# Start and end of a graph layer: 22 dummy products, interleaved score products, first loads on two queues, last squares moved

### Which function is being tuned?

```python
Xw = X @ Wv + bv
sj = Xw @ aw[:d, 0]
si = Xw @ aw[d:, 0]
e = leaky_relu(sj[:, None, :] + si[:, :, None] + ab[0], 0.2)
alpha = A * exp(e)
transition = alpha / (sum(alpha, -1, keepdims=True) + 1e-12)
H = 0; Xk = X
for k in range(3):
    H = H + Xk @ Wk[k] + bk[k]
    Xk = transition @ Xk
x = layernorm(x + relu(H))
```

### Which lines change?

The dummy products become 22 instead of 16. The eight score instructions (four products, two instructions each in the trace) no longer stand in one block before the wide products of the second weight matrix, but one product behind each of these. The first half of the first graph's features and Wv are loaded by ScalarE's queue instead of SyncE's. At the end the squares of the last graph's first two blocks come ahead of the second normalisation of the graph before it.

```diff
--- before.py
+++ after.py
@@ -35,7 +35,7 @@
 ROWSUM_EPS = 1e-12
 LN_EPS = 1e-5
 PAR = 2
-WARM_UP = 16
+WARM_UP = 22
 SQUARE = 32
 
 
@@ -220,10 +220,8 @@
             def load_w(k, cols, loaded):
                 sp.dma_start(w_raw[:, :, cols], Wk[k].rearrange("(k p) n -> p k n", p=P)).then_inc(loaded, 16)
 
-            sp.dma_start(xT_in[0][:, :, 0:HALF], xT_of[0, 0][:, :, 0:HALF]).then_inc(x0_loaded, 16)
             load_w(1, slice(0, D), w1_loaded)
             load_w(2, slice(D, WA), w2_loaded)
-            sp.dma_start(wvT[:, :, :], WvT).then_inc(v_loaded, 16)
             load_w(0, slice(WA, WA + D), w_loaded)
             sp.dma_start(xT_in[0][:, :, HALF:N], xT_of[0, 0][:, :, HALF:N]).then_inc(xT_loaded[0], 16)
             sp.wait_ge(zeroed, 1)
@@ -451,30 +449,29 @@
             first_blocks = [(b, k, slice(b * P, (b + 1) * P)) for b in ALL[:2] for k in range(KB)]
             w1, w2 = slice(0, D), slice(D, WA)
 
-            def first_high(cols, starts):
-                for b, k, rows in first_blocks:
-                    nc.tensor.matmul(ps_a[:, b, cols], xT_hi[0][:, k, rows], w_hi[:, k, cols], start=starts and k == 0,
-                                     stop=False)
-
-            def first_low(cols):
-                for b, k, rows in first_blocks:
-                    nc.tensor.matmul(ps_a[:, b, cols], xT_lo[0][:, k, rows], w_hi[:, k, cols], start=False, stop=False)
+            def score_product(n):
+
+                k, e = n // KB, n % KB
+                end = nc.tensor.matmul(ps_b[:, 1, 2 * k:2 * k + 2], wvT[:, e, k * P:(k + 1) * P], a_bv_sb[:, e, 0:2],
+                                       start=e == 0, stop=e == KB - 1)
+                if n == KB * KB - 1:
+                    end.then_inc(score_done, 1)
 
             pe.wait_ge(w1_hi_ready, 1)
             pe.wait_ge(xh_ready, 2)
-            first_high(w1, True)
+            for b, k, rows in first_blocks:
+                nc.tensor.matmul(ps_a[:, b, w1], xT_hi[0][:, k, rows], w_hi[:, k, w1], start=k == 0, stop=False)
             pe.wait_ge(x_split, 2)
-            first_low(w1)
+            for b, k, rows in first_blocks:
+                nc.tensor.matmul(ps_a[:, b, w1], xT_lo[0][:, k, rows], w_hi[:, k, w1], start=False, stop=False)
+            pe.wait_ge(w2_hi_ready, 1)
             pe.wait_ge(a_loaded, 16)
             pe.wait_ge(v_loaded, 16)
-            for k in range(KB):
-                for e in range(KB):
-                    end = nc.tensor.matmul(ps_b[:, 1, 2 * k:2 * k + 2], wvT[:, e, k * P:(k + 1) * P],
-                                           a_bv_sb[:, e, 0:2], start=e == 0, stop=e == KB - 1)
-            end.then_inc(score_done, 1)
-            pe.wait_ge(w2_hi_ready, 1)
-            first_high(w2, False)
-            first_low(w2)
+            for n, (b, k, rows) in enumerate(first_blocks):
+                nc.tensor.matmul(ps_a[:, b, w2], xT_hi[0][:, k, rows], w_hi[:, k, w2], start=False, stop=False)
+                score_product(n)
+            for b, k, rows in first_blocks:
+                nc.tensor.matmul(ps_a[:, b, w2], xT_lo[0][:, k, rows], w_hi[:, k, w2], start=False, stop=False)
             pe.wait_ge(w12_ready, 2)
             for b, k, rows in first_blocks:
                 end = nc.tensor.matmul(ps_a[:, b, :], xT_hi[0][:, k, rows], w_lo[:, k, 0:WA], start=False,
@@ -611,7 +608,9 @@
                 act.wait_ge(res_ready, done(g4, 4))
                 act.dma_start(out_of[q, u], res[u][:, :, :].rearrange("p b d -> p (b d)")).then_inc(stored[u], 16)
 
+            act.dma_start(xT_in[0][:, :, 0:HALF], xT_of[0, 0][:, :, 0:HALF]).then_inc(x0_loaded, 16)
             act.dma_start(a_bv_sb[:, :, :], a_bv).then_inc(a_loaded, 16)
+            act.dma_start(wvT[:, :, :], WvT).then_inc(v_loaded, 16)
             act.wait_ge(ident_ready, 1)
             nc.scalar.activation(warm[:, :], ident[:, 0:1], ACT.Exp)
             act.wait_ge(x0_loaded, 16)
@@ -698,12 +697,12 @@
             v_high(LOOPED + 4, 1, 1)
             normalise(LOOPED, 0, 0)
             deviations(LOOPED, 0, 1)
-            normalise(LOOPED, 0, 1)
             act.wait_ge(mean_done, 4 * G - 2)
             act.wait_ge(stored[1], 16 * LAST)
             for b in range(2):
                 nc.scalar.activation(res[1][:, b, :], y[1][:, b, :], ACT.Square, bias=last_minus_mean[:, b:b + 1],
                                      accum_out=dev_sum[:, b:b + 1]).then_inc(dev_done, 1)
+            normalise(LOOPED, 0, 1)
             act.wait_ge(norm_ready, 4 * G - 2)
             for b in range(2):
                 nc.scalar.activation(res[1][:, b, :], y[1][:, b, :], ACT.Identity, bias=last_shift[:, b:b + 1],
```

### Where does the old version spend its time?

How to read it: one execution, slowest core, us unless ns; L and a number is a source line. 1 busy time by engine, 2 the same in 40 slices (tenths; PEclk the granted TensorE clock), 3 DMA queues, 4 the chain that set the end, 5 groups by cost and what they waited for, 6 DMA issues and landing times.

```text
span 338.6 us, 7169 instructions
## 1 busy us (share of the span) xinstructions
PE 329.4 (97%) x2342; PEld 311.2 (92%) x2342; DVE 262.2 (77%) x623; ACT 213.5 (63%) x479; POOL 72.1 (21%) x139
## 2 busy tenths in 40 slices
PE   7999999999999999999999999999999999999991
PEld 7989999989999998999999899999989999898991
DVE  2476888969787796868879697886969789695974
ACT  3474638566585766659477574948657485765853
POOL 1202030402213031220402222040222204021232
PEclk9999999999999999999999999999999999999997
DMA  6816523443524254362335435154543414203013
GB/s 222 336 55 202 204 52 124 185 146 135 206 105 133 104 186 155 124 212 71 143 132 186 155 124 193 55 173 137 184 157 124 166 61 185 85 34 123 1 66 125
DMA packets 13488, 47.12 MB, mean 139 GB/s; under 512 B 1823, under 2 KB 3362, under 8 KB 11426
## 3 DMA queue, kind: packets, MB, share of 16 engines
q1 hardware_dynamic: 11170, 39.36, 34.4%
q10 hardware_dynamic: 2304, 7.61, 5.7%
HBM read 38.54 MB, written 8.42 MB: 139 GB/s over the span
## 4 chain that ended last, share of the span: by engine, by line
PE 93%; ACT 1%; POOL 1%; DMA 1%; issue 1%; DVE 1%; POOLq 0%; SPq 0%; DVEq 0%; ACTq 0%
PE ps_u L423 9%; PE ps_a L374 9%; PE ps_a L375 9%; PE ps_a L373 9%; PE ps_u L427 8%; PE ps_u L425 8%; PE ps_u L439 8%; PE ps_u L440 8%; PE ps_u L438 8%; PE ps_b L398 4%; PE ps_b L397 4%; PE ps_b L396 4%; DMA w_raw<-Wk_dram 1%; PE ps_a L456 1%; ACT res L597 1%
## 5 line engine op out<-in xcount | busy, mean ns | idle before, releaser
L440 PE MATMUL ps_u<-v_hi,al_lo 128*128 128x256 f32 x256 | 72.1, 282 | 0.0
L438 PE MATMUL ps_u<-v_hi,al_hi 128*128 128x256 f32 x256 | 72.0, 281 | 0.0
L439 PE MATMUL ps_u<-v_lo,al_hi 128*128 128x256 f32 x256 | 72.0, 281 | 0.0
L423 PE MATMUL ps_u<-g_hi,al_hi 128*128 128x258 f32 x240 | 68.2, 284 | 0.0
L427 PE MATMUL ps_u<-g_hi,al_lo 128*128 128x258 f32 x240 | 67.7, 282 | 0.0
L425 PE MATMUL ps_u<-g_lo,al_hi 128*128 128x256 f32 x240 | 67.5, 281 | 0.0
L556 ACT ACTIVATE g_hi<-ps_a 128x256 fp32r<-128x256 f32 x64 | 24.6, 385 | 52.1 <-PE ps_a L375 50.6
L752 DVE SCALAR_TENSOR_TENSOR alpha<-alpha,factors,adj_in 128x512 f32<-128x512 f32 x64 | 45.3, 749 | 12.9 <-ACT alpha L575 12.5
L374 PE MATMUL ps_a<-w_lo,xT_hi 128*128 128x512 f32 x124 | 49.2, 397 | 0.0
L373 PE MATMUL ps_a<-w_hi,xT_hi 128*128 128x512 f32 x124 | 49.1, 396 | 0.0
L375 PE MATMUL ps_a<-w_hi,xT_lo 128*128 128x512 f32 x124 | 49.0, 395 | 0.0
(11 more groups left out here) (106 smaller groups left out, 691.4 us busy)
## 6 DMA issues: line engine op xcount, KB each, us to landing
adj_in<-adjT_dram SPq DMA_DIRECT2D x16, 1024.0 KB, 4.8
x_in<-x_dram SPq DMA_DIRECT2D x16, 512.0 KB, 5.4
xT_in<-xT_dram SPq DMA_DIRECT2D x15, 512.0 KB, 6.0
out_dram<-res ACTq DMA_DIRECT2D x14, 512.0 KB, 2.7
si_wide<-si_row SPq DMA_DIRECT2D x15, 256.0 KB, 4.6
w_raw<-Wk_dram SPq DMA_DIRECT2D x3, 256.0 KB, 3.9
xT_in<-xT_dram SPq DMA_DIRECT2D x2, 256.0 KB, 4.7
out_dram<-res SPq DMA_DIRECT2D x1, 512.0 KB, 2.6
```

The costliest lines, as they stand in the source:

```text
L423: nc.tensor.matmul(bank[:, 0:U1], al_hi[u][:, j, cols], g2_hi[u][:, j, :], start=j == 0, stop=False)
L438: nc.tensor.matmul(bank, al_hi[u][:, j, cols], v_hi[u][:, j, :], start=j == 0, stop=False)
L439: nc.tensor.matmul(bank, al_hi[u][:, j, cols], v_lo[u][:, j, :], start=False, stop=False)
L440: end = nc.tensor.matmul(bank, al_lo[u][:, j, cols], v_hi[u][:, j, :], start=False, stop=j == NB - 1)
```

### How long did it take before?

| what | value |
|---|---|
| median of 3 runs | 340.5 us (339.25 to 340.69) |
| the profiled execution's own time | 340.37 us |
| its span in the trace | 338.6 us |
| TensorE, matmul | 329.4 us busy (97%), 2342 instructions |
| VectorE | 262.2 us busy (77%) |
| ScalarE | 213.5 us busy (63%) |
| GpSimd | 72.1 us busy (21%) |
| TensorE's share of the chain that ended last | 93% |

### What was predicted before the run?

TensorE, with 97% of the span, was taken to bound the kernel, so only start and tail could gain: 340.5 - 3.1 (start) - 0.5 (end), about 336.9 us, range 335.5 to 339.5.

### What happened to the run time?

New time over old: 0.9914, so faster.

The kernel after the change takes 336.9 us, the median of 16 runs (336.52 to 337.47). The kernel before, timed beside it and with its three earlier runs, takes 339.44 us, the median of 16 (336.55 to 340.75). The ratio is 0.9914 with a 95% interval of 0.9899 to 0.993: faster by 0.9%, or 2.9 us; the two medians as they stand are 2.5 us apart. The spread matters as much as the median: 4.2 us between the slowest and the fastest execution before, 0.95 us after.

The account below looks back on a forecast made before the run.

Parts of the forecast that it names:

- The main cause: Kernel start: 22 dummies run straight into wide products, so TensorE's pace rises near 7 us instead of at 13.85.
- The pause: Before the first useful product: the 16 dummies stopped 0.8 us early, given with narrow score products as before the late rise.
- The size at the start: Work from 5.77 to 13.85 us halves, saving 4 us, against 0.6 later start and 0.3 at low pace: some 3.1 stay.
- the next bound: At the start: the chain from the scores through three splits to the first products_b bounds next, close behind.
- The base: Whole kernel: the time before the change, taken as 340.5 us, from which the gains were subtracted.
- The loads: At the start: loads on two queues bring the weights somewhat earlier, but behind the dummies that hides.
- The interleaved score products: Rival at the start: narrow products break the wide run, no earlier rise; with later start and score wait, up to 341.0 us.
- The end: Tail: squares skip two normalisations of about 0.55 us each; last store 0.6 us earlier, less store overlap: 0.5 us gained.

### Why was the prediction right, and where it was off?

**The main cause, right: TensorE's pace rises early.** It was forecast that 22 dummies would close the pause of 0.8 us ahead of the first useful product and so bring TensorE from half to full pace near 7 us instead of 13.85. With the dummies raised from 16 to 22 and nothing else changed, the kernel took 337.49 us beside 340.47 before, 3.0 us less. With everything else changed and the dummies left at 16, it fell into two groups, near 336.8 and near 339.9 us. What the change bought is an early rise in every execution. Half pace shows in the products' durations, 0.43 us for 128x512 against 0.23, the lower and the upper of TensorE's two levels, 1.2 and 2.4 GHz. The granted clock reads 1.00 in both stretches of the kernel before, because its record in the trace begins only at 13.57 us; in the kernel after it begins at 5.59. These entries are where the durations change.

On this the Trainium skill, "TensorE: Matmul & The Clock Gate" (Part 1: The HAM clock gate), says that the array starts throttled, that activity releases it, and that the number of products before the release differs between runs of one kernel. The runs agree: in the kernel with everything changed but the dummies, the rise came near 6.5 us in the execution that was traced, and seven of twelve executions of the same kernel were 3.2 us slower, about what a rise near 13.6 us costs; none of the seven was traced.

**The pause, right in direction, too strict.** The forecast gave the pause behind the dummies as what had kept the pace down. Holding the same 16 dummies back by 1.5 us, so that no pause was left, gave 337.91 us with none of 11 executions above 338.6. But 22 dummies followed by a pause also gave 337.92 us at the median, with 3 of 12 executions from 339.3 to 341.2. The five kernels without a pause, 45 executions in all, never took more than 338.6 us. So in these samples late rises occur only behind a pause, but a pause does not force them: the kernel before has it too, and 5 of its 55 executions stayed under 338.5 us. And work without a pause is not enough alone: in the kernel before TensorE worked from 5.77 us to its rise at 13.57 without one. Of that, 1.68 us went to the narrow score products, which the forecast had also blamed. No run here moved them alone, so their part, and what exactly TensorE must have done before a rise, stay open.

**The size at the start, right by errors that cancel.** It was counted as 4 us saved, less 0.6 us for a later start and 0.3 us still at half pace: 3.1 us. The first products with Wk[0] and the score columns (products_b) came 2.97 us earlier, at 10.88 instead of 13.85. But in the traces the first useful product starts only 0.07 us later (5.84 instead of 5.77), because the last dummies already ran at full pace, and none of the useful products was left at half pace. Against these 0.8 us to the good stand two items that were not counted: TensorE waited 0.29 us for Wv, and the work itself did not halve. It took 8.08 us before and 4.75 us, without that wait, after; 4 had been expected. Four 128x256 products, for example, went from 0.85 to 0.48 us in the chain with 22 dummies alone. That the sum came out is luck in part. The chain from the scores through three splits had been named as the next bound, close behind, and it is: its last split ends at 10.60 us in the kernel after, and the first of products_b starts at 10.65 in the timeline.

**The base, off.** The sum started from 340.5 us as if the kernel before always rose late. Its 16 runs go from 336.55 to 340.75 us with a median of 339.44, since some executions rise earlier by themselves. The forecast gain was 3.6 us; the ratio of 0.9914 is 2.9 us, and the medians are 2.5 us apart. The forecast time of 336.9 us is the measured one because the changed kernel no longer depends on that; the kernel before does, and three runs of it were too few to show its early rises.

**The loads, right on the first weights, a wait left out.** It was said that two queues bring the weights earlier and that the dummies hide it. The first weight matrix did come earlier: its split starts at 3.49 us instead of 5.26 with one queue, well before the dummies end. What was left out is Wv, for which TensorE waited 0.29 us in the traced execution of the kernel after. With both loads back on SyncE's queue the kernel took 336.51 us, 0.4 us less than the whole change in other runs; 0.2 us of that shows at the start of the two traces (products_b begin at 10.68 against 10.88 us), the rest is not traced to a wait. That the second queue itself costs time is not shown: Wv landed at 6.9 to 7.4 us in three traces with two queues and at 6.8 to 7.5 in five with one. The Trainium skill, "DMA: Bandwidth & Descriptors" (Issuing engines are not separate DMA queues), says that loads from several engines interleave on the same DMA engines and that only the time to issue is saved. For Wv the traces show less than that: issued 0.56 us earlier, it took 4.8 to 5.3 us to land instead of 4.2 to 4.9, so that nothing was gained. For the first weight matrix they show more: issued 0.76 us earlier (0.73 against 1.49), it was split 1.8 us earlier, since the order of the loads changed too; the features, issued at the same time in both, were split 0.33 us later (4.93 against 4.60).

**The interleaved score products, no gain shown.** They had been named as the risk that would break the run of wide products. They did not: the early rise came with them and without them. The kernel with 22 dummies, interleaving and the new end, but the old loads, took 336.51 us against 337.49 with 22 dummies alone; of that 1.0 us the end gives 0.6 to 0.7, so 0.3 to 0.4 us of the medians are left. The traces of the two kernels do not show them: products_b begin at 10.68 us with the interleaving and at 10.71 without.

**The end, right, slightly under-sized.** 0.5 us had been counted for the squares that no longer wait for two normalisations, less the overlap of the stores. With the old order put back the kernel took 337.6 us, 0.7 us more than the whole change in other runs; in the traces the last reciprocal roots start 0.63 us later behind the same mean, and the span ends 0.6 us later. The overlap cost nothing visible.

### What carries over to other kernels?

Where a kernel begins with dummy products to raise TensorE's pace, let them run into the first useful product without a pause, and judge by the durations of one shape and by the spread of many runs, not by one trace: here a spread of 4.2 us before and 0.95 us after was the mark of a rise that had been left to chance. Price each part of a bundle alone: of the four here the dummies gave nearly all, the new end about 0.6 us, and for the other two no gain is shown. Moving a load to a second queue brings forward what stood behind it in the first; look which load is waited for, since that one, Wv, landed no earlier here.

### What did the runs show of the hardware?

With 16 dummies and a pause of only 0.28 us behind them in the traced execution, seven of twelve executions were still 3.2 us slower than the rest, with nothing between the two groups (337.18 to 339.76 us). That so short a pause leaves two separate outcomes had not been expected.

Once risen, the pace outlasted a pause of 1.55 us: the four 128x256 products behind it took 0.70 us.

In all eight traces the record of the granted clock begins only where the products' durations halve, between 4.09 us (22 dummies and a pause) and 13.57 us (the kernel before). A granted clock of 1.00 ahead of that is no record and not full pace.
